# Level 2 of a wavelet pyramid issued one step later, with level 3 and the corner adds behind it

**Profile.** One profiled execution on the slowest core, in us unless ns is written; L12 is line 12 of the kernel. 1 busy time (PEld: TensorE's weight loads), 2 busy tenths in 40 slices (PEclk: granted clock), 3 DMA queues, 4 the chain that ended last, 5 costly groups with the idle time before them and its releaser, 6 DMA issues.

```text
span 1410.0 us, 18859 instructions
## 1 busy us (share of the span) xinstructions
PE 1206.1 (86%) x5632; PEld 711.5 (50%) x5632; DVE 1079.9 (77%) x1280; ACT 1153.0 (82%) x1282; POOL 712.4 (51%) x1316
## 2 busy tenths in 40 slices
PE   4888888888888888888888888888888888888886
PEld 2555445545554554455455545544554555455443
DVE  4677778787777777787877777787878777777874
ACT  4788888888888888888888888888888888888886
POOL 3455545544554554455445545544554555455443
PEclk9999999999999999999999999999999999999999
DMA  9899999999999999999999999999999999999966
GB/s 381 342 394 393 390 386 393 391 386 389 394 391 385 391 393 391 384 392 393 384 392 392 392 383 392 392 390 385 392 393 384 389 391 395 383 390 393 389 241 238
DMA packets 139281, 537.08 MB, mean 381 GB/s; under 512 B 8193, under 2 KB 8193, under 8 KB 139265
## 3 DMA queue, kind: packets, MB, share of 16 engines
q1 hardware_dynamic: 139264, 536.90, 99.2%
HBM read 268.44 MB, written 268.44 MB: 381 GB/s over the span
## 4 chain that ended last, share of the span: by engine, by line
PE 83%; ACT 7%; issue 6%; POOL 2%; DMA 1%; DVE 1%; POOLq 0%; ACTq 0%; SPq 0%
PE l_ps L381 11%; PE l_ps L356 9%; PE l_ps L382 8%; PE l_ps L383 8%; PE l_ps L363 8%; PE l_ps L355 8%; PE l_ps L359 8%; PE l_ps L361 8%; ACT l L443 6%; PE l_ps L391 4%; PE l_ps L392 2%; PE mean_ps L341 2%; PE l_ps L393 2%; POOL l L255 2%; PE mean_ps L342 2%
## 5 line engine op out<-in xcount | busy, mean ns | idle before, releaser
L431 ACT ACTIVATE squares<-xs,negm 128x4096 bf16<-128x4096 f32 x128 | 475.0, 3711 | 4.2
L255 POOL TENSOR_TENSOR l<-l,col_fix 128x4 f32<-128x4 f32 x128 | 27.8, 217 | 603.6 <-ACT l L443 603.6
L305 DVE SCALAR_TENSOR_TENSOR h<-xs 128x2048 f32<-128x2048 f32 x128 | 291.6, 2278 | 8.5 <-DMA xs<-x_dram 8.5
L311 DVE SCALAR_TENSOR_TENSOR h<-xs,h 128x2040 f32<-128x2040 f32 x128 | 291.0, 2274 | 0.0
L222 POOL TENSOR_TENSOR newt<-r 128x1 f32<-128x1 f32 x128 | 270.3, 2112 | 37.9 <-DVE ve L273 37.9
L470 ACT ACTIVATE xs<-xs,negmr,r_plus 128x2048 f32<-128x2048 f32 x128 | 269.2, 2103 | 0.0
L381 PE MATMUL l_ps<-l,w_first 128*128 128x256 f32 x256 | 92.6, 442 | 179.9 <-POOL l L255 179.9
L458 ACT ACTIVATE l<-l_ps 128x256 f32<-128x256 f32 x128 | 49.0, 383 | 169.1 <-PE l_ps L383 169.1
L272 DVE RECIPROCAL r<-std 128x1 f32<-128x1 f32 x128 | 21.1, 165 | 213.5 <-ACT std L451 213.5
L283 DVE SCALAR_TENSOR_TENSOR xs<-l,r,xs 128x512 f32<-128x512 f32 x128 | 99.1, 774 | 80.2 <-POOL r L230 80.2
L317 DVE SCALAR_TENSOR_TENSOR a<-h 128x1024 f32<-128x1024 f32 x128 | 156.9, 1225 | 4.4
(11 more groups left out here) (83 smaller groups left out, 2445.2 us busy)
## 6 DMA issues: line engine op xcount, KB each, us to landing
xs<-x_dram SPq DMA_DIRECT2D x256, 1024.0 KB, 10.7
y_dram<-xs SPq DMA_DIRECT2D x256, 1024.0 KB, 6.1
```

What stands on the lines that cost most here:

```text
L305: nc.vector.scalar_tensor_tensor(h1[:, b], v[:, :, 0:W:2], 2.0, v[:, :, 1:W:2], ALU.mult, ALU.add).then_inc(h1_part, 1)
L311: nc.vector.scalar_tensor_tensor(h1[:, b, :, 1:W1], v[:, :, 1:W - 2:2], 1.0, h1[:, b, :, 1:W1], ALU.mult, ALU.add, accum_out=hsum[:, b:b + ...
L431: nc.scalar.activation(squares[:], xs[:, u % SLOTS, :], ACT.Square, bias=negm[:, b:b + 1], accum_out=sumsq[:, b:b + 1]).then_inc(sumsq_rea ...
```

**Starting point.**

| what | value |
|---|---|
| time, median of 3 runs | 1411.79 us (1411.63 to 1413.0) |
| the profiled execution: time, span | 1411.72 us, 1410.0 us |
| TensorE matmul busy | 1206.1 us, 86% |
| ScalarE busy | 1153.0 us, 82% |
| VectorE busy | 1079.9 us, 77% |
| GpSimd busy | 712.4 us, 51% |
| TensorE idle before L381, released by GpSimd L255 | 179.9 us in all |
| DMA from 300 to 600 us (loads and stores) | 389 GB/s, share 1.02 |
| DMA from 10 to 20 us (loads alone) | 412 GB/s, share 1.02 |
| L465, the beside scaling, mean of one | 1227 ns |
| L292, one corner add, mean of one | 481 ns |
| chain that ended last | TensorE 83%, ScalarE 7%, issue 6%, GpSimd 2% |

**Reference program.**

```python
def _wavelet_pyramid(x, levels=3):
    k1 = jnp.array([0.25, 0.5, 0.25])
    K = jnp.outer(k1, k1)[None, None]
    result = x
    for level in range(levels):
        sh, sw = H // 2 ** level, W // 2 ** level
        temp = result[:, :, :sh, :sw].reshape(B * C, 1, sh, sw)
        approx = conv(temp, K, padding='SAME')
        down = approx[:, :, ::2, ::2]
        result = result.at[:, :, :sh // 2, :sw // 2].set(down)
    return result

def _gn(v, G=16, eps=1e-5):
    g = v.reshape(B_, G, C_ // G, H_, W_)
    m, s = mean(g, axis=(2, 3, 4)), var(g, axis=(2, 3, 4))
    return ((g - m) / jnp.sqrt(s + eps)).reshape(v.shape)

x = x + _wavelet_pyramid(_gn(x))
```

**Change tried.** TensorE issues level 2 of the group before (`u - 1`) behind level 1 and the variance of the present group, and level 3 of the group `u - 2`. ScalarE evicts level 2 of the group before as the last act of a step, and its beside scaling moves behind the level 1 evictions and the root. VectorE adds the corner of group `u - 2` ahead of level 1 of group `u - 1`. The tail has two steps instead of one, and loads go 6 places ahead instead of 7.

```diff
-AHEAD = 7
+LAG_L3 = 2
+AHEAD = 6
...
-        TAIL = [(LAPS, u) for u in range(LAG)]
+        TAIL = [(LAPS, u) for u in range(LAG_L3)]
...
-                if later(lap * SLOTS, k, 1) and not (last and k + AHEAD >= SLOTS):
+                if later(lap * SLOTS, k, SLOTS - AHEAD) and not (last and k + AHEAD >= SLOTS):
                     load(lap + (k + AHEAD) // SLOTS, (k + AHEAD) % SLOTS)
...
-            def finish(base, k):
+            def add_level1(base, k):
...
+            def add_corner(base, k):
+                b = k % 2
+                d = slice(b, b + 1)
+                img = rows(k % SLOTS)[:, 0:TOP].rearrange("p (c s) w -> p c s w", s=RPP)
                 dve.wait_ge(l3_ps_ready, base + k + 1)
-                img = top.rearrange("p (c s) w -> p c s w", s=RPP)
...
+                if exists(base, u - LAG_L3):
+                    add_corner(base, u - LAG_L3)
                 if exists(base, k):
-                    finish(base, k)
+                    add_level1(base, k)
...
                     mean(base, u)
-                if exists(base, u - LAG):
-                    level3(base, u - LAG)
+                if exists(base, u - LAG_L3):
+                    level3(base, u - LAG_L3)
                 if exists(base, u):
                     level1(base, u)
                     variance(base, u)
-                    level2(base, u)
+                if exists(base, u - LAG):
+                    level2(base, u - LAG)
...
                     moments(base, u)
-                if done:
-                    scale_beside(base, u - LAG)
-                if make:
                     evacuate1(base, u)
                     root(base, u)
                 if done:
+                    scale_beside(base, u - LAG)
                     scale_bottom(base, u - LAG)
-                if make:
-                    evacuate2(base, u)
+                    evacuate2(base, u - LAG)
```

**Estimate beforehand.** The prediction took a new loop through ScalarE's level 2 eviction and level 3 as the bound, period 10.60 us. 1411.8 less 22 for the period plus 3 at the end gave about 1393 us, range 1376 to 1418.

**Outcome.** Change in run time: -2.5%.

| | before | after |
|---|---|---|
| time, median | 1411.71 us (1410.96 to 1413.0, 4 runs) | 1377.05 us (1376.15 to 1377.63, 4 runs) |
| span of the profiled execution | 1410.0 us | 1375.9 us |

The ratio is 0.9753, 95% interval 0.9736 to 0.977: 34.7 us less. The forecast was 1393 us, with a range of 1376 to 1418; the direction is as forecast, the gain is nearly twice the 19 us that the sum gave.

The account below looks back on a forecast made before the run.

Parts of the forecast that it names:

- the sum: Whole run: 1411.8 us, less 22 for the shorter period, plus 3 at the end, about 1393 us.
- a new loop: Level 3 of step u+1 needs ScalarE's level 2 eviction ending step u: 10.5 to 10.7 us, plus about 0.1.
- the loop over VectorE and the mean: Root, second horizontal sum, mean, level 3, level 1: put near 10.45 us, as the lower bound.
- the period: Steady part, one group: 10.60 us, 0.17 less than before, so about 22 us over 128 groups.
- the end: Last group's level 3 (about 1.1 us) and two corner adds (0.48 each) behind its last scaling: about 3 us more.
- the hand-over: From ScalarE's level 2 eviction to TensorE's level 3: about 0.1 us in each period.
- The wait: TensorE's wait, 1.39 us ahead of level 2 before the change, moves to the first matmul of level 3.
- The other side: ScalarE-TensorE hand-overs cost 0.3 us more than taken: loop 10.9 us, time about 1430 us; chance of slower 0.2.

**Why the prediction had the direction right and the gain too small.**

**Main cause.** Level 2 left the loop over TensorE, ScalarE and GpSimd. In the kernel before, TensorE stood idle 1.39 us a group between level 1 and level 2, for the level 1 eviction and GpSimd's column fix, and level 2's own time followed in the same loop. One step later its input has long been there. The period fell from 10.77 to 10.51 us, which is some 32 of the 34.7 us. The shorter look-ahead of the loads and the new order on ScalarE, tried together on the kernel before, measured 1413.06 us against 1411.78: they bring nothing. The later level 3 and corner adds, which the later level 2 asks for, were not tried apart from it.

**The next bound.** The prediction said that a new loop closes almost as tightly: level 3 needs the level 2 eviction, which stands at the end of ScalarE's step behind the level 1 evictions, the root and both scalings. This held: the loop runs from level 3 through level 1 to the level 1 evictions (5.66 us), from there to the level 2 eviction (4.42) and back to level 3 (0.43), 10.51 us in all. With the beside scaling put back ahead of the level 1 evictions, into ScalarE's idle time, the changed kernel took 1358.53 us instead of 1377.05, at a period of 10.36 us; and one more 128x1 operation of VectorE ahead of its second horizontal sum, on the loop over VectorE and the mean, cost nothing in the changed kernel (1377.22 us) but 8.8 us once the beside scaling was early. So most of the 1.4 us of idle time that the change opened was not turned into time: 0.26 us a group were gained, and the new order on ScalarE withheld another 0.15.

**The term that was mis-sized: the period.** It was put at 10.60 us and measured 10.51; times 128 groups that is 12 of the 16 us between 1393 and 1377. The other 4 us are the end, 1.9 us dearer in the sum than it was, and the start, which was left out (both below). The prediction named 1.15 to 1.23 us for the beside scaling and 2.00 to 2.10 us for the bottom scaling. Its 10.60 comes out of the lower of the two figures each time: 5.65 + 1.30 + 1.15 + 2.00 + 0.38, and 0.1 for the hand-over from ScalarE to TensorE, are 10.58. The middle of its figures would have given 10.67, and a forecast of about 1402 us. The lower figures are the right ones, although the prediction gave no reason for them: the chain pays the spacing of starts, not the length of an operation. In the timeline of the changed kernel (start us, length us; L472 is the beside scaling, L477 the bottom scaling, L465 the level 2 eviction, L397 the first matmul of level 3):

```profile
719.49 1.25 ACT L472 ACTIVATE xs<-xs,negmr,r_plus 128x1024 f32<-128x1024 f32 x1
...
720.63 2.09 ACT L477 ACTIVATE xs<-xs,negmr,r_plus 128x2048 f32<-128x2048 f32 x1
```

The first is 1.25 us long and the second starts after 1.14. Likewise L477 at 710.12 is 2.10 us long and L465 starts at 712.11, after 1.99. What was too large is above all the hand-over, put at about 0.1 us: it is 0.05 (L465 ends at 712.49, the weight load of L397 starts at 712.54). With that the sum would have been 10.53; rounding and the two spacings make up the rest.

The Trainium skill, "ScalarE: Activation LUTs", section "What ACT_TABLE_LOAD costs", gives 280 ns plus 0.833 ns per element for an activation with its bias by pointer, 93 ns more for each further pointer operand, and says that back-to-back activations overlap by about 93 ns. For the two scalings, which take scale and bias by pointer, an estimate from that page is 1.23 and 2.08 us of length and 1.13 and 1.99 us of spacing; the trace agrees, with 1.25 and 2.10 of length and 1.13 to 1.14 and 1.99 of spacing.

**The wait.** The prediction had TensorE's wait move to the first matmul of level 3. It moved to the first matmul of the mean instead (0.94 us idle, released by VectorE's second sum), and only 0.15 us of wait stand ahead of level 3. The prediction had put this loop near 10.45 us, without the working, and taken it as the lower bound; it is 10.36 us where it binds. The piece that came out shorter is the one from the root to the second sum, 0.55 us from start to start with the beside scaling early (709.65 and 710.20) and 0.64 in the kernel before (706.38 and 707.02); why is open. The loop that holds the kernel is the one with the short wait, since a wait early in the step costs nothing so long as a later operation waits as well.

**The end and the start.** About 3 us were added for the end, for level 3 (1.1 us) and two corner adds (0.48 us each), which are 2.1 us. From the last group's first level 1 eviction to the issue of the last store it did take 2.8 us more (1402.96 - 1394.30 = 8.66 before, 1370.53 - 1359.07 = 11.46 after). That the size is near 3 is luck: the two named terms took 2.25 us (from the start of level 3 at 1368.28), and two that were not named took 1.3, ScalarE's wait of 0.86 us for the last level 2 and the eviction behind it. (In the kernel before 0.49 us stood behind the last scaling, and 0.26 us more ahead of it.) Moreover the bottom half of the last group now leaves alone, 3.52 us ahead, so that less is in flight behind the last store: from its issue to the end of the span 7.0 us before, 5.4 after. Net 1.1 us. The start was left out of the sum. There the kernel after gains 2.9 us by the level 1 eviction of the fourth group (59.23 us before, 56.30 after), of which the shorter period explains 0.8. In the kernel before the chain of the second group runs through a slow column fix and a slow level 2 (chain of waits, start us, us):

```profile
34.61 2.28 POOL l L255
36.89 0.04 issue
36.94 1.22 PE l_ps L381 x2
38.15 0.85 PE l_ps L382 x2
39.01 0.85 PE l_ps L383 x2
```

In the steady part these take 0.20, 0.72, 0.45 and 0.45 us. The windows of the kernel before (stretch in us, its length, the busy times of TensorE, its weight loads, VectorE, ScalarE and GpSimd, then TensorE's granted clock, the share and the GB/s of the transfers) show the clock at 0.53 of its full 2.4 GHz on the mean from 35 to 40 us, that is, at 1.2 GHz for nearly all of it. In the 5 us ahead TensorE was idle for 1.87 us, the first part of the 3.81 us that it stood idle up to level 2's first matmul at 36.94:

```profile
30.00:35.00 5.00, 3.13 (x14) 1.00 (x10) 3.78 (x6) 4.78 (x7) 0.39 (x1) 1.00 1.03 410
35.00:40.00 5.00, 3.06 (x7) 2.49 (x8) 4.19 (x5) 1.25 (x1) 4.45 (x8) 0.53 1.02 408
40.00:45.00 5.00, 5.00 (x24) 3.69 (x24) 1.36 (x4) 2.41 (x4) 0.34 (x2) 0.79 1.03 410
```

The kernel after has a slow-clock stretch of its own in its first groups, 0.62 on the mean from 25 to 30 us and 0.70 from 30 to 35, and reaches the second group's level 1 eviction later (35.29 us against 32.85); but no matmul waits for a column fix there. How the 2.1 us divide between the two was not tried.

The account of the two spans, 1410.0 and 1375.9 us: 124 steady periods shorter by 0.26 us are 32.3 us less ((1394.30 - 59.23) / 124 = 10.767; (1359.07 - 56.30) / 124 = 10.506), the start 2.9 less, the end 1.1 more: 34.1.

**The other side.** That hand-overs 0.3 us dearer would make the kernel slower did not occur: the one on the loop is 0.05 us. (The 1430 us that the prediction gave for that case lay outside its own range.) Nor did the transfers bind. They ran at 399 GB/s after and at 404 with the beside scaling early, and the wait for loads ahead of VectorE's first sum stayed at 8 us in the whole run.

**What to carry to other kernels.**

When a stage is moved one step later to take it out of a loop, write down every loop that is left, each by the spacing of starts, and move along what stands in the tightest of them: here the later level 2, with the beside scaling left in ScalarE's idle time ahead of the level 1 evictions, brings 53 us (1411.78 to 1358.53), and the order that came with it gives 18.5 of them back. The chain of waits shows one loop. To see another that is nearly as tight, or that binds behind it, compare the spacing of weight loads in front of an operation with the spacing where nothing is waited for; a small operation added to one loop at a time settles which of them has slack.

**What the runs showed of the hardware.**

An operation of 128x1 on VectorE, 0.15 to 0.16 us long, cost its successor only 0.07 us behind a like operation: 8.8 us for 128 of them where they stood on the loop that binds. This is not so for every pair: the reciprocal ahead of them (128x1, 0.16 us) starts 0.18 us before its own successor (709.14 and 709.32 in the changed kernel).

A small GpSimd operation that starts while VectorE works on two inputs in SBUF can take until VectorE is done. In the changed kernel, in the steady part and in the last step (timeline: start us, length us; L315 is VectorE's second horizontal sum, L223 and L224 begin GpSimd's coefficients):

```profile
698.89 2.27 DVE L315 SCALAR_TENSOR_TENSOR h<-xs,h 128x2040 f32<-128x2040 f32 x1
699.05 2.17 POOL L223 TENSOR_TENSOR newt<-r 128x1 f32<-128x1 f32 x1 [0.25 <-DVE ve L274]
...
701.17 0.19 POOL L224 TENSOR_TENSOR newt<-r,half_t 128x1 f32<-128x1 f32 x1
```

```profile
1360.94 0.19 POOL L223 TENSOR_TENSOR newt<-r 128x1 f32<-128x1 f32 x1 [0.25 <-DVE ve L274]
1361.09 0.19 POOL L224 TENSOR_TENSOR newt<-r,half_t 128x1 f32<-128x1 f32 x1
```

L223 and its successor start 2.12 us apart while VectorE runs L315, and 0.15 us apart when VectorE has nothing to do. In the steady part of the kernel before, GpSimd's last coefficient and its product for the column fix (L233, L249) stand beside the level 1 adds and take 0.64 and 0.68 us; in the kernel after they stand beside a corner add, which has one input in PSUM, and take 0.19 and 0.20 us (L234, L250). GpSimd's busy time fell from 712.4 to 598.7 us with that. The slow column fix above is the same: it ran from 34.61 us, just behind the start of VectorE's second sum at 34.55. By the Trainium skill, "SBUF — State Buffer", section "Who interferes with whom", a VectorE instruction with two inputs in SBUF contends with a GpSimd instruction that reads SBUF; the section calls the shared ports an exclusive lock and says that the order of issue decides which of the two is blocked. The trace agrees: L315 has two inputs in SBUF, and L223 ends at 701.22, just behind its end at 701.16. In the kernel after no GpSimd operation stands in the chain of waits, so this is not seen to cost time there.
